# Attention's value products: one 512-column product for the probabilities' high plane, and two adds per tile on VectorE

## The chip, the cores and the metric

The kernel runs on one core of one Trainium2 chip. The metric is the device time of one execution in microseconds (us). A tile is 128 rows of the activations.

## The reference

The input x is 4 batches of 2048 tokens with 256 features, float32. Three steps follow each other, each on layer-normalised x and added to x:

```
x = x + 0.5 * ffn(layernorm(x))
x = x + attention(layernorm(x))        # causal, one head of 256
x = x + 0.5 * ffn(layernorm(x))

attention: Q = z Wq, K = z Wk, V = z Wv
           weights = softmax(causal(Q K^T / sqrt(256)))
           out = weights V
ffn:       gate, up: 256 -> 704; h = silu(gate) * up; down: 704 -> 256,
           with blockwise FP4 quantisation of both operands of each product
```

## The kernel before

x stays in SBUF for the whole kernel (`x_sb`, 64 tiles of 256 columns). The stages are the first FFN, attention, the second FFN. Each engine's program is written out in its own order, and engines meet through counting semaphores. [...]

Attention goes through 16 tiles per batch and 4 batches. The index i is a tile of queries within its batch. It attends to i+1 blocks of 128 keys. Work is staged in slots s; in slot s TensorE makes the scores of tile s (`pe_scores`, L1839), the weighted values of tile t = s - 3 (`pe_pv`, L1851) and one of four auxiliary product groups that prepare a coming group of keys and queries: the query side (L1817) and the values (L1824). The batch's last three tiles fall into the first three slots of the next batch.

For the scores VectorE (`dve_softmax`) adds the causal mask to the diagonal block (L1351), takes the row maximum in chunks of up to 512 columns (L1353, L1356) and makes the exp's bias (L1358). ScalarE makes exp twice: as the float16 high plane (L913) and as float32 with the row sum (L904). GpSimd subtracts them to the low plane (L636). Both planes are transposed by DMA on the SyncE queue (L475, L476) into `pT[color][plane]`, blocks of 128x128.

`pe_pv(b, i)` (L1843 on) waits for the transposed high plane. It takes the products of all key blocks with the high probabilities, once against the values' high plane and once against their low plane, then waits for the transposed low plane and takes its products with the values' high plane. All accumulate in 256 columns of one PSUM bank, the last one signals `pv`. The values of a block lie in `vs[:, block, plane, :]`, the two planes of 256 columns side by side.

`ps_o` names the output banks: 6, 2 and 7. `out_bank` takes bank 2 for tiles 0 and 2 of a batch, bank 7 for the very last tile, bank 6 for all others. Before `pe_pv` writes a bank it waits (L1875) on `o_add` for the tile that last used it.

`dve_attention_add(b, i, col)` (L1360 on) makes the reciprocal of the row sum (L1365), scales it to a factor (L1367), waits for `pv` and adds factor x PSUM to the tile of `x_sb` in place (L1371); this signals `o_add`. `dve_slot` sets its place on VectorE: before the slot's low-plane subtraction for slots 0 and 2 of a batch, after it up to slot 8, and at the slot's end, after the statistics for later tiles (L1295, L1307) and the normalised z (L1322), beyond slot 8. ScalarE copies each auxiliary product group as a high plane (L896) and VectorE makes its low plane (`dve_aux_lo`, L1340), which frees the auxiliary bank; two such banks alternate in slots 0 to 8, later there is one.

In the last batch the slots from 7 on also hold the preparation of the second FFN, and its first gate and up products (L1804) stand between the last tiles' value products. The adds of the last two tiles are placed in the second FFN's first pairs (`dve_edge_pair`), whose down products (L1763) wait for `o_add`.

Of the kernel before, what the change touches and what calls it, by code (L numbers as in the profile page):

```python
# [5 lines left out]
def macaron_block_kernel(nc, x_in, wq_in, wk_in, wv_in, wg_in, wu_in, wd_in, out):  # L6
# [8 lines left out]
    ALU, ACT, AX = mybir.AluOpType, mybir.ActivationFunctionType, mybir.AxisListType  # L15

    P = 128
    B, T, D = x_in.shape
# [9 lines left out]
    GT = 4  # L28
# [34 lines left out]
    with ctx:  # L63
# [3 lines left out]
        def sem(name):  # L67
            return ctx.enter_context(nc.semaphore(name))
# [24 lines left out]
        def carve(cols, dt=f32):  # L93
            words = cols if dt in (f32, i32) else (cols + 1) // 2
            words += -words % 8
            v = arena[:, at[0]:at[0] + words]
            at[0] += words
            assert at[0] <= ARENA, at[0]
            return (v if dt == f32 else v.bitcast(dt))[:, 0:cols]
# [10 lines left out]
        xs = carve(2 * XB)  # L110
# [24 lines left out]
        vs = carve(NS * GT * 2 * D, f16).rearrange("p (t l d) -> p t l d", l=2, d=D)  # L135
# [7 lines left out]
        pT = {c: [carve(P_CAP[c] * P, f16).rearrange("p (k r) -> p k r", r=P) for _ in range(2)] for c in (1, 3, 0, 2)}  # L143
# [4 lines left out]
        smax, rrec, ofac = (carve(1) for _ in range(3))  # L148
# [48 lines left out]
        ps = ctx.enter_context(nc.psum_tensor("ps", [P, 8, 512], f32))  # L197
# [3 lines left out]
        ps_dn = [ps[:, 6 + u, 0:D] for u in range(2)]  # L201
        ps_m = ps[:, 7, :]
        ps_s = ps[:, 0:6, :].rearrange("p a c -> p (a c)")
        ps_o = [ps[:, k, 0:D] for k in (6, 2, 7)]
        ps_a, ps_b = ps[:, 7, :], ps[:, 5, :]
        ps_a0 = [ps[:, k, :] for k in (1, 2, 4, 5)]

# [36 lines left out]
        pT_hi, pT_lo = ({c: sem(f"prob_{n}_landed_{c}") for c in P_CAP} for n in ("hi", "lo"))  # L244
        z_T, pv = sem("z_T_landed"), sem("pv_product")
        o_rec, o_fac, o_add = sem("rowsum_inverse"), sem("out_factor"), sem("attention_added")
        keys_z, keys_v = sem("keys_z_copied"), sem("keys_v_copied")
        stored = sem("stored")

# [84 lines left out]
        def color(i):  # L334

            i %= TB
            return (1, 3)[i] if i < 2 else i % 3

        def landed(b, i):

            b, i = (b + i // TB, i % TB)
            same = [k for k in range(TB) if color(k) == color(i)]
            return (b * len(same) + (same.index(i) + 1)) * 16
# [7 lines left out]
        def out_bank(b, i):  # L351

            if b == B - 1 and i % TB == TB - 1:
                return 2
            return 1 if i % TB in (0, 2) else 0
# [20 lines left out]
        def key_slot(c, i):  # L376

            return NS - 1 if c == 0 and i % TB < GT else c
# [667 lines left out]
        V = nc.vector  # L1046
# [134 lines left out]
        def dve_last_add(i):  # L1181

            dve_attention_add(B - 1, i, ((B - 1) * TB + i) * D)
# [176 lines left out]
        def dve_attention_add(b, i, col):  # L1360

            q = b * TB + i

            V.wait_ge(p_exp, q + 1)
            V.reciprocal(rrec, rsum[i % 4]).then_inc(o_rec, 1)  # L1365
            V.wait_ge(o_rec, q + 1)
            V.tensor_scalar(ofac, rrec, cst[:, C_V:C_V + 1], None, ALU.mult).then_inc(o_fac, 1)  # L1367
            V.wait_ge(o_fac, q + 1)
            V.wait_ge(pv, q + 1)
            xs = x_sb[:, bass.ds(col, D)]  # L1370
            V.scalar_tensor_tensor(xs, ps_o[out_bank(b, i)], ofac, xs, ALU.mult, ALU.add).then_inc(o_add, 1)  # L1371

        def dve_slot(b, s, last=False):
            g, q, t = b * NG + s // GT, b * TB + s, s - LAG
# [5 lines left out]
            def add_part():  # L1380
                if t >= 0:
                    dve_attention_add(b, t, (b * TB + t) * D)
# [460 lines left out]
        def pe_pv(b, i):  # L1843

            nc.tensor.wait_ge(pT_hi[color(i)], landed(b, i))
            steps = [(k, pl, vl) for pl, vls in ((0, (0, 1)), (1, (0,))) for k in range(i + 1) for vl in vls]
            for s, (k, pl, vl) in enumerate(steps):
                if s == 2 * (i + 1):
                    nc.tensor.wait_ge(pT_lo[color(i)], landed(b, i))
                vt = key_slot(k // GT, i) * GT + k % GT  # L1850
                m = nc.tensor.matmul(ps_o[out_bank(b, i)], pT[color(i)][pl][:, k, :], vs[:, vt, vl, :], start=(s == 0),  # L1851
                                     stop=(s == len(steps) - 1))
            m.then_inc(pv, 1)

        def pe_slot(b, s, last=False):
# [16 lines left out]
            def weighted_values():  # L1872
                if t >= 0:
                    if added_before(b, t) >= 0:
                        nc.tensor.wait_ge(o_add, added_before(b, t) + 2)  # L1875
                    if out_bank(b, t) == 2:
                        nc.tensor.wait_ge(aux_lo, B * NG * GT)
                    if t % GT == 0:
                        nc.tensor.wait_ge(aux_lo, (b * NG + t // GT + 1) * GT)
                    if t == GT:  # L1880
                        nc.tensor.wait_ge(keys_v, b * 16 + 16)
                    pe_pv(b, t)
# [123 lines left out]
```

## Time and profile before

| | |
|---|---|
| device time, median of 3 runs | 1204.92 us (1203.48 to 1205.08) |
| the profiled execution's own time: its span, first to last instruction | 1201.5 us |
| TensorE busy | 1158.2 us, 96% |
| VectorE busy | 966.5 us, 80% |
| ScalarE busy | 798.8 us, 66% |
| GpSimd busy | 519.6 us, 43% |
| value products (L1851) | 1632, 188.7 us |
| adds of the result (L1371) | 64, 31.0 us |

The profile is of one execution. PE is TensorE's matmul, PEld its weight load, which can run beside a matmul; DVE is VectorE, ACT ScalarE, POOL GpSimd, SP SyncE. L12 is line 12 of the kernel. A busy time is the union of the instructions' intervals; a matmul's recorded duration includes its way through the array, so that consecutive matmuls overlap, and their cost is read from start to start. In a timeline a row gives the start in us, the duration in us, the engine, line and operation, what is written and read, the count of merged instructions, and in brackets the engine's idle time before it with what ended it. Attention lies between about 404 and 858 us.

### The profile page before, as it was taken

To read this page: it belongs to the slowest core of one execution; us is meant where nothing else is said; L and a number is where in the kernel's file an instruction comes from. 1 tells how busy PE (TensorE), PEld (TensorE's weight loads), DVE (VectorE), ACT (ScalarE), POOL (GpSimd) and SP (SyncE) were. 2 spreads that over 40 slices of the span, in tenths; PEclk is the share of its full clock that TensorE was granted. 3 is DMA by queue.
4 is the path that set the end of the run, shared out by engine and by line. 5 is a ranking of instruction groups with operands and counts; after the bars stand their busy time and mean duration, and the time that the engine had idled before them with its cause. 6 is when DMAs were issued, how large, how long until landed. Compare 5 with 4: busy or idle time off the path is not lost.

```text
span 1201.5 us, 23958 instructions
## 1 busy us (share of the span) xinstructions
PE 1158.2 (96%) x7707; PEld 750.2 (62%) x7707; DVE 966.5 (80%) x2813; ACT 798.8 (66%) x1574; POOL 519.6 (43%) x532
## 2 busy tenths in 40 slices
PE   4899999999999999999999999999999999999997
PEld 2365665665665666776676667666666666666664
DVE  8989999999998776566548655663899999999996
ACT  7888788888875365344535443765677887788862
POOL 2454454454452154435444444444444444444431
PEclk9999999999999999999999999999999999999999
DMA  7555555565563465646566655757256555555565
GB/s 190 114 110 111 114 116 107 119 125 113 113 113 73 108 118 100 128 93 123 93 124 113 110 100 117 108 102 108 54 105 121 119 112 109 119 116 117 110 114 116
DMA packets 463264, 134.44 MB, mean 112 GB/s; under 512 B 441808, under 2 KB 462416, under 8 KB 463184
## 3 DMA queue, kind: packets, MB, share of 16 engines
q1 hardware_dynamic: 462096, 132.44, 57.4%
q10 hardware_dynamic: 1088, 1.05, 0.3%
q8 instruction: 36, 0.59, 0.2%
q14 instruction: 44, 0.36, 0.1%
HBM read 11.34 MB, written 8.39 MB: 16 GB/s over the span
## 4 chain that ended last, share of the span: by engine, by line
PE 60%; DVE 4%; issue 2%; ACT 1%; DMA 1%; POOL 0%; DVEq 0%; ACTq 0%; POOLq 0%
PE ps L1804 19%; PE ps L1851 13%; PE ps L1839 13%; PE ps L1763 10%; PE ps L1817 3%; PE ps L1824 3%; DMA arena<-arena 1%; DVE arena L1353 1%; DVE arena L1340 0%; ACT arena L904 0%; DVE arena L1169 0%; DVE arena L1135 0%; DVE x_sb L1179 0%; ACT arena L896 0%; DVE arena L1322 0%
## 5 line engine op out<-in xcount | busy, mean ns | idle before, releaser
L1804 PE MATMUL ps<-wguT,arena 128*128 128x512 f16 (+1 forms) x2304 | 481.4, 364 | 5.7 <-DMA wguT<-arena 2.5
L1804 PEld LDWEIGHTS ps<-wguT,arena 128*128 128x128 f16 x2304 | 225.6, 98 | 228.2 <-issue 5.1
L1763 PE MATMUL ps<-wdT,arena 128*128 128x256 f16 x2176 | 260.1, 274 | 12.8 <-DMA arena<-arena 9.1
L601 POOL TENSOR_TENSOR arena<-arena 128x704 f32<-128x704 f32 x128 | 193.2, 1509 | 171.3 <-DVE arena L1121 170.9
L1763 PEld LDWEIGHTS ps<-wdT,arena 128*128 128x128 f16 x2176 | 210.8, 98 | 58.8 <-DVE x_sb L1179 17.2
L636 POOL TENSOR_TENSOR arena<-arena 128x128 f16<-128x128 f32 (+7 forms) x64 | 143.9, 2248 | 207.6 <-ACT arena L904 122.5
L913 ACT ACTIVATE arena<-ps,arena,cst 128x128 f16<-128x128 f32 (+7 forms) x64 | 80.4, 1257 | 171.5 <-DVE arena L1358 171.4
L1851 PE MATMUL ps<-arena 128*128 128x256 f16 x1632 | 188.7, 273 | 1.7 <-DVE x_sb L1371 1.6
L1839 PE MATMUL ps<-arena 128*128 128x512 f16 (+3 forms) x960 | 187.1, 347 | 1.1 <-ACT arena L904 1.1
L786 ACT ACTIVATE arena<-ps,cst 128x704 f32<-128x704 f32 x128 | 107.8, 842 | 104.0 <-PE ps L1804 81.4
L1851 PEld LDWEIGHTS ps<-arena 128*128 128x128 f16 x1632 | 158.7, 98 | 27.0 <-DVE x_sb L1371 2.7
L1108 DVE SCALAR_TENSOR_TENSOR arena<-ps,cst,arena 128x704 f32<-128x704 f32 x128 | 120.8, 943 | 51.3 <-PE ps L1804 24.9
L1839 PEld LDWEIGHTS ps<-arena 128*128 128x128 f16 x960 | 90.9, 98 | 88.4 <-ACT arena L904 2.3
L590 POOL TENSOR_TENSOR arena<-arena 128x512 f32<-128x512 f32 x64 | 68.8, 1075 | 167.7 <-DVE arena L1059 167.7
L793 ACT ACTIVATE arena<-arena 128x704 int16<-128x704 f32 x128 | 100.5, 786 | 48.2 <-POOL arena L601 46.8
L1353 DVE TENSOR_REDUCE arena<-ps 128x1 f32<-128x512 f32 (+3 forms) x160 | 96.1, 608 | 24.0 <-PE ps L1839 21.8
L1169 DVE TENSOR_TENSOR arena<-arena 128x1408 f16<-128x1408 f16 x128 | 114.1, 892 | 1.3 <-issue 0.6
L1112 DVE TENSOR_REDUCE arena<-arena 128x44 f32<-128x704 f32 x128 | 112.0, 875 | 0.1
L799 ACT ACTIVATE arena<-arena 128x704 f16<-128x704 int16 x128 | 100.2, 783 | 2.4
L1340 DVE SCALAR_TENSOR_TENSOR arena<-ps,arena 128x512 f16<-128x512 f32 x64 | 43.8, 686 | 60.2 <-ACT arena L896 60.1
L904 ACT ACTIVATE arena<-ps,arena,cst 128x128 f32<-128x128 f32 (+7 forms) x64 | 80.0, 1250 | 9.6 <-POOL arena L636 9.6
L1371 DVE SCALAR_TENSOR_TENSOR x_sb<-ps,arena,x_sb 128x256 f32<-128x256 f32 x64 | 31.0, 484 | 61.2 <-PE ps L1851 59.7
(131 smaller groups left out, 1340.2 us busy)
## 6 DMA issues: line engine op xcount, KB each, us to landing
out_dram<-x_sb SPq DMA_DIRECT2D x32, 256.0 KB, 2.7
x_sb<-in_L_attn_x_dram SPq DMA_DIRECT2D x30, 256.0 KB, 3.2
arena<-arena SPq DMA_TRANSPOSE x384, 3.5
arena<-arena SPq DMA_DIRECT2D x8, 256.0 KB, 2.7
arena<-arena SPq DMA_DIRECT2D x4, 512.0 KB, 3.0
arena<-in_L_ffn_w_down_dram SPq DMA_DIRECT2D x1, 704.0 KB, 6.0
arena<-in_L_ffn_w_up_dram SPq DMA_DIRECT2D x1, 640.0 KB, 4.8
x_sb<-in_L_attn_x_dram ACTq DMA_DIRECT2D x2, 256.0 KB, 5.7
```

Of the source, the lines that this page charges most:

```text
L601: g.tensor_tensor(hy[u].rearrange("p (j b) -> p b j", j=BL), h[u].rearrange("p (b j) -> p b j", j=BL), hri[u].unsqueeze(2).to_broadcast([P ...
L636: nc.gpsimd.tensor_tensor(pq[k][1][:, 0:w], prob[:, 0:w], pq[k][0][:, 0:w], ALU.subtract).then_inc(p_lo, 1)
L786: nc.scalar.activation(sg[u], ps_gate[u], ACT.Silu, scale=cst[:, C_G:C_G + 1]).then_inc(h_silu, 1)
L793: nc.scalar.activation(hn[u], hy[u], ACT.Copy, scale=CELLS, bias=-0.5).then_inc(h_n, 1)
L1108: V.scalar_tensor_tensor(h[u], ps_up[u], cst[:, C_U:C_U + 1], sg[u], ALU.mult, ALU.mult).then_inc(h_h, 1)
L1112: V.tensor_reduce(ham[u], h[u].rearrange("p (b j) -> p b j", j=BL), axis=AX.X, op=ALU.max, apply_absolute_value=True).then_inc(h_amax, 1)
L1169: V.tensor_tensor(hq[u].rearrange("p (l j b) -> p l j b", l=2, j=BL), hc[u].rearrange("p (j b) -> p j b", j=BL).unsqueeze(1).to_broadcast( ...
L1353: m = V.tensor_reduce(scmax[:, c:c + 1], ps_s[:, c0 + c * GW:c0 + end], axis=AX.X, op=ALU.max)
L1763: i = nc.tensor.matmul(ps_dn[w % 2], hT[w][:, c * P:(c + 1) * P], wdT[:, k, :], start=(s == 0), stop=(s == len(DOWN_STEPS) - 1))
L1804: i = nc.tensor.matmul(psf[:, 1536 * u + lo:1536 * u + hi], xv[:, u, xl, kt, :], wguT[:, wl, lo // P:hi // P, kt, :], start=(s == 0), stop ...
L1839: m = nc.tensor.matmul(ps_s[:, c0:c0 + w], y[:, k, yl, qc:qc + P], zT[:, k, zl, k0:k0 + w], start=(s == 0), stop=(s == KT * 3 - 1))
L1851: m = nc.tensor.matmul(ps_o[out_bank(b, i)], pT[color(i)][pl][:, k, :], vs[:, vt, vl, :], start=(s == 0), stop=(s == len(steps) - 1))
```

## The change

The high plane's two products of a key block become one: the 128x128 block of high probabilities is the stationary operand, and both value planes, 512 columns, are the moving one. The result fills a whole PSUM bank: its first half holds high x high, its second half high x low. The low plane's product of 256 columns still goes into the first half. VectorE then adds the first half to x with the factor and, after a wait for that, the second half; only this signals `o_add`.

```
-        ps_o = [ps[:, k, 0:D] for k in (6, 2, 7)]
+        ps_o = [ps[:, k, :] for k in (6, 2, 7)]
...
+        o_half = sem("attention_first_half_added")
...
             xs = x_sb[:, bass.ds(col, D)]
-            V.scalar_tensor_tensor(xs, ps_o[out_bank(b, i)], ofac, xs, ALU.mult, ALU.add).then_inc(o_add, 1)
+            o = ps_o[out_bank(b, i)]
+            V.scalar_tensor_tensor(xs, o[:, 0:D], ofac, xs, ALU.mult, ALU.add).then_inc(o_half, 1)
+            V.wait_ge(o_half, q + 1)
+            V.scalar_tensor_tensor(xs, o[:, D:2 * D], ofac, xs, ALU.mult, ALU.add).then_inc(o_add, 1)
...
             nc.tensor.wait_ge(pT_hi[color(i)], landed(b, i))
-            steps = [(k, pl, vl) for pl, vls in ((0, (0, 1)), (1, (0,))) for k in range(i + 1) for vl in vls]
-            for s, (k, pl, vl) in enumerate(steps):
-                if s == 2 * (i + 1):
+            o = ps_o[out_bank(b, i)]
+            for pl in range(2):
+                if pl:
                     nc.tensor.wait_ge(pT_lo[color(i)], landed(b, i))
-                vt = key_slot(k // GT, i) * GT + k % GT
-                m = nc.tensor.matmul(ps_o[out_bank(b, i)], pT[color(i)][pl][:, k, :], vs[:, vt, vl, :], start=(s == 0),
-                                     stop=(s == len(steps) - 1))
+                n = (2 - pl) * D
+                for k in range(i + 1):
+                    vt = key_slot(k // GT, i) * GT + k % GT
+                    m = nc.tensor.matmul(o[:, 0:n], pT[color(i)][pl][:, k, :],
+                                         vs[:, vt, :, :].rearrange("p l d -> p (l d)")[:, 0:n],
+                                         start=(pl == 0 and k == 0), stop=(pl == 1 and k == i))
             m.then_inc(pv, 1)
```

## Rows read from the trace of the kernel before

**Rows 1.** The page's head: span, busy time and share of each engine.
```profile
span 1201.5 us, 23958 instructions
...
PE 1158.2 (96%) x7707; PEld 750.2 (62%) x7707; DVE 966.5 (80%) x2813; ACT 798.8 (66%) x1574; POOL 519.6 (43%) x532
```

**Rows 2.** Busy time by windows, 412 to 858 us: start:end, length, engines.
```profile
412.00:858.00 446.00, 441.89 (x3150) 303.14 (x3149) 281.10 (x826) 228.61 (x332) 202.32 (x138) 1.00 0.59 106
```

**Rows 3.** The page's costliest groups: busy us, mean ns | idle before, releaser.
```profile
L1851 PE MATMUL ps<-arena 128*128 128x256 f16 x1632 | 188.7, 273 | 1.7 <-DVE x_sb L1371 1.6
...
L1851 PEld LDWEIGHTS ps<-arena 128*128 128x128 f16 x1632 | 158.7, 98 | 27.0 <-DVE x_sb L1371 2.7
...
L1371 DVE SCALAR_TENSOR_TENSOR x_sb<-ps,arena,x_sb 128x256 f32<-128x256 f32 x64 | 31.0, 484 | 61.2 <-PE ps L1851 59.7
```

**Rows 4.** Timeline of TensorE, third batch: start us, us, instructions.
```profile
648.96 2.75 PE L1839 MATMUL ps<-arena 128*128 128x512 f16 x12
651.55 1.80 PE L1851 MATMUL ps<-arena 128*128 128x256 f16 x15
653.19 1.46 PE L1817 MATMUL ps<-arena,m_sb 128*128 128x512 f16 x6
```

**Rows 5.** Timeline of VectorE, end of the second batch.
```profile
611.20 0.48 DVE L1371 SCALAR_TENSOR_TENSOR x_sb<-ps,arena,x_sb 128x256 f32<-128x256 f32 x1 [1.18 <-PE ps L1851]
...
624.78 0.48 DVE L1371 SCALAR_TENSOR_TENSOR x_sb<-ps,arena,x_sb 128x256 f32<-128x256 f32 x1 [1.72 <-PE ps L1851]
```

**Rows 6.** Timeline of TensorE, same stretch: tiles 13 and 15.
```profile
611.74 4.76 PE L1851 MATMUL ps<-arena 128*128 128x256 f16 x42 [0.33 <-DVE x_sb L1371]
...
625.47 5.40 PE L1851 MATMUL ps<-arena 128*128 128x256 f16 x48
```

**Rows 7.** Timeline of VectorE, second batch, slots 3 to 8.
```profile
527.16 0.21 DVE L1367 TENSOR_SCALAR arena<-arena,cst 128x1 f32<-128x1 f32 x1
527.41 0.48 DVE L1371 SCALAR_TENSOR_TENSOR x_sb<-ps,arena,x_sb 128x256 f32<-128x256 f32 x1
...
531.67 0.69 DVE L1340 SCALAR_TENSOR_TENSOR arena<-ps,arena 128x512 f16<-128x512 f32 x1
...
540.23 0.69 DVE L1353 TENSOR_REDUCE arena<-ps 128x1 f32<-128x512 f32 x1 [0.63 <-PE ps L1839]
541.52 0.30 DVE L1351 TENSOR_TENSOR ps<-ps,mask 128x128 f32<-128x128 f32 x1 [0.60 <-PE ps L1839]
...
547.05 0.69 DVE L1353 TENSOR_REDUCE arena<-ps 128x1 f32<-128x512 f32 x1 [0.32 <-PE ps L1839]
...
548.63 0.68 DVE L1340 SCALAR_TENSOR_TENSOR arena<-ps,arena 128x512 f16<-128x512 f32 x1
```

**Rows 8.** Timeline of TensorE, second batch: auxiliary groups of slots 6 and 9.
```profile
532.53 1.47 PE L1824 MATMUL ps<-wv_sb,arena 128*128 128x256 f16 x12
...
549.37 1.47 PE L1817 MATMUL ps<-arena,m_sb 128*128 128x512 f16 x6
```

**Rows 9.** Timeline of VectorE, the same place in the first and last batch.
```profile
430.00 0.69 DVE L1353 TENSOR_REDUCE arena<-ps 128x1 f32<-128x512 f32 x1 [0.52 <-PE ps L1839]
...
766.21 0.69 DVE L1353 TENSOR_REDUCE arena<-ps 128x1 f32<-128x512 f32 x1 [1.33 <-PE ps L1839]
```

**Rows 10.** Timeline of VectorE, last batch, slots 11 and 12.
```profile
796.42 0.48 DVE L1371 SCALAR_TENSOR_TENSOR x_sb<-ps,arena,x_sb 128x256 f32<-128x256 f32 x1
796.82 1.88 DVE L1353 TENSOR_REDUCE arena<-ps 128x1 f32<-128x512 f32 x3
```

**Rows 11.** Timeline of TensorE, last batch.
```profile
803.22 2.77 PE L1839 MATMUL ps<-arena 128*128 128x512 f16 x12 [0.86 <-ACT arena L904]
...
828.46 4.76 PE L1851 MATMUL ps<-arena 128*128 128x256 f16 x42 [0.65 <-DVE x_sb L1371]
```

**Rows 12.** Busy time by windows, 900 to 940 us, second FFN.
```profile
900.00:940.00 40.00, 40.00 (x263) 25.48 (x261) 37.33 (x110) 33.62 (x81) 18.67 (x22) 1.00 0.59 118
```

## The prediction

> **What bounds the kernel now.** I read the head of the page first: TensorE is busy for 96% of a span of 1201.5 us and VectorE for 80% [rows 1]. An average over three stages says little about one, so the attention stage comes next, by the busy times of its stretch: of 446 us TensorE is busy 441.9 and VectorE 281.1 [rows 2]. So TensorE is full there and VectorE has 165 us of idle time, and the questions are what a product of TensorE costs, and whether VectorE's idle time lies where new work falls. The page's costliest groups give the parts: 1632 value products of 256 columns (L1851), as many weight loads of 98 ns, and 64 adds of 484 ns (L1371) [rows 3]. Then the timelines of TensorE and VectorE, side by side. They show attention as a chain of TensorE work that breaks at a few places, and the breaks end at a VectorE or ScalarE instruction.
>
> **What it removes: products.** Tile i has i+1 key blocks, so a batch has 1+2+...+16 = 136 blocks and four batches have 544 (1632 / 3). Each block takes three 256-column products now and takes one of 512 and one of 256 afterwards. The columns stay: 768 per block. What goes is one product's fixed cost and one weight load. Twelve 512-column products start at 648.96 and what follows starts at 651.55: 2.59 / 12 = 215.8 ns each. Fifteen 256-column products take 651.55 to 653.19: 1.64 / 15 = 109.3 ns each [rows 4]. A pair costs 218.6 ns, the merged product 215.8, the saving is 2.8 ns, times 544 = 1.5 us. The weight load that goes (98 ns) already fits beside a product of 109.3 ns, so its 53 us lie beside other work and are worth nothing. Bounds for the 544: nothing saved at one end (0 us), and at the other each weight load exposed in full (544 x 98 ns = 53 us). Dearer than now is excluded, since the 512-column products of the scores already run at 215.8 into full banks. I take 1.5 us, the value of rows with these very widths.
>
> The Trainium skill speaks to this twice, in "TensorE: Matmul & The Clock Gate", Back-to-back issue gap: it puts a product at N/2.4 + 2.5 ns in isolation, and calls a sustained stream of load and product pairs at N=512 a matter of about 131 ns each. By the first an estimate of the saving is 544 x 2.5 = 1.4 us; by the second, against 218.6 ns for the pair, it is an estimate of 48 us. The trace agrees with the first (215.8 ns) and not with the second.
>
> **What it adds: a second add per tile, 64 in all.** Each reads 128x256 of PSUM and adds into the same x_sb, and it waits for the first. The existing add takes 484 ns [rows 3]. A dependent successor on VectorE starts about 0.04 us after its predecessor's end: L1367 starts at 527.16 and lasts 0.21, the add starts at 527.41 [rows 7]. So the attention_added signal comes 0.48 + 0.04 = 0.52 us later per tile. Bounds: 0.40 us, if the dependence cost nothing (after the add at 796.42 the next, independent instruction starts 0.40 later [rows 10]), and 0.69 us, what the nearest longer instruction of the kind (512 columns, L1340) lasts [rows 7]. I take 0.52. That is 33 us of VectorE work, against 165 us idle. Most lands where VectorE waits for TensorE or ScalarE and costs nothing. It costs where something on TensorE is due at once:
>
> *Tile 13 of each batch.* The product group of tile 13 needs the output bank that tile 12 has just filled, with only six 128-column products in between (none in the last batch). In the third batch the add starts at 611.20 as tile 12 ends, and TensorE has idled 0.33 us when it goes on at 611.74 [rows 5, 6]; in the last it idles 0.65 at 828.46 [rows 11]. The add is wholly exposed: 4 x 0.52 = 2.1 us.
>
> *Tile 15 of the first three batches.* The add of tile 14 starts at 624.78 and ends at 625.26; TensorE starts tile 15 at 625.47, straight after the scores, without idle time [rows 5, 6]. The signal comes at 625.78 instead, and with 0.06 to the first product (as from 611.68 to 611.74) this is 625.84: 0.37 late, rounded to 0.4 since TensorE's weight load then has no lead, 3 x 0.4 = 1.2 us. In the last batch FFN products lie in between.
>
> *Tiles 3 to 9, where slots are short.* Here VectorE is nearly full. The first add (527.41) pushes the z scaling, the next softmax and the low plane at 531.67, which ends at 532.36; TensorE's value projection, which must have that bank empty, starts at 532.53 [rows 7, 8]. With 0.52 more it is about 0.4 late. Up to the low plane at 548.63, for which the projection at 549.37 already waits (ends at 549.31), five adds have come in, 2.60 us. VectorE can swallow only its idle time: 0.63 + 0.60 + 0.32 = 1.55 us in the second batch [rows 7, 8]. So TensorE is 1.05 late there, the 0.4 included. The third batch repeats the pattern: 1.05 again. The first has 0.52 in place of 0.63 [rows 9], so 1.44 in all: 1.16. The last has no statistics to make for a next batch and 1.33 us idle at 766.21 [rows 9] on top of the 0.63 and 0.60, so all but the first 0.4 is swallowed. Sum: 1.16 + 1.05 + 1.05 + 0.4 = 3.7 us. In the longer slots VectorE idles far more than 0.52 each time, as 1.72 ahead of the add at 624.78 [rows 5], and the lag is gone.
>
> *One exp in the last batch.* FFN preparation fills VectorE around the add at 796.42; three maxima follow without idle time, then the exp, and TensorE idles 0.86 for it at 803.22 [rows 10, 11]. One add more: 0.5 us.
>
> What is queued behind the new wait on VectorE is the next softmax's maxima, the statistics or a low plane; those are the items just counted. The probabilities' transposes on the SyncE queue wait for value products of an earlier tile and for GpSimd, and every idle time of TensorE named here ends at VectorE or ScalarE, none at a DMA, so I let a shift of half a microsecond stay in the three-tile lag and cost nothing; without that cover it would be up to 0.52 per tile group again, which the cascade below prices. The two last adds fall into the second FFN's start; TensorE is full in that stage (40.00 of 40 us) [rows 12], so it gives back nothing of what attention loses. I count nothing for these two adds, as other products of TensorE lie beside them; bare they would be 2 x 0.52 = 1.0 us.
>
> The Trainium skill has a rule against the change, in "VectorE: DVE Perf Modes", Rules for kernel authors: keep the count of instructions down, not the semaphores, because each pays its pipeline flush. The rows have both: 0.40 us from start to start without a dependence, 0.52 by my estimate with one. By the rule alone the semaphore would be free and the terms would shrink by a quarter.
>
> **The sum.** -1.5 + 2.1 + 1.2 + 3.7 + 0.5 = +6.0 us on the profiled execution, whose own time the page gives as its span, 1201.5, so 1207.5. The median of the runs is 1204.92, 3.4 above it; that part is outside the span and stays. Forecast: 1210.9 us, slower by 0.5%.
>
> **The rivals.**
> Absorbed lag: VectorE's order lets the short slots swallow the adds, and only the exposed ones at the batch ends pay. For it: VectorE is idle for 165 us. Against it: the idle pieces between the first add and 548.63 are listed and too small. -1.5 + 2.1 + 1.2 = +1.8: 1206.7.
> Cascade: the lag in the short slots also makes exp and so the scores two tiles on late, and the low-plane copies that ScalarE releases; each short-slot delay then counts twice. For it: the idle time at 803.22 ends at an exp, and that exp at VectorE [rows 10, 11]. Against it: nowhere else do the rows show TensorE waiting for an exp, and the scores need the exp of two tiles before. +6.0 + 3.7 = +9.7: 1214.6.
> The other side, faster: the 256-column stream is held by its weight loads, 98 of 109.3 ns [rows 3, 4], and a 512-column product escapes that. It acts in every pair of tiles' products, up to 98 ns x 544 = 53 us, less the 7.5 us of adds: 45.5 us faster, 1159.4; it decides the sign from 7.5 / 544 = 14 ns a pair on. This is also where the Trainium skill's 131 ns would lead. Against it: the score products show 215.8 ns with the same loads.
> That the merge is not what runs (a product cut in two again) would cost the 1.5 us: 1212.4, inside my forecast's range.
>
> **How the numbers follow.** Forecast 0.62 (its own range 1208.5 to 1213), absorbed 0.16, cascade 0.15, faster stream 0.04, other 0.03. A measurement can tell about 0.2%, 2.4 us, from no change. The absorbed case is within that; a tenth of the forecast's mass may fall under it as well if the adds are 0.40. Faster by over 0.2%: 0.05; within: 0.13; slower: 0.82. Range for 8 in 10: 1206.3 to 1214.
>
> **What would show it.** In the changed profile: 544 products of 512 and 544 of 256 columns at L1851's successor, at 216 and 109 ns spacing; 128 adds of 484 ns, the second 0.52 after the first; TensorE idle ahead of tile 13 of 0.85 us (1.2 in the last batch); about 0.4 ahead of tile 15; waits for the low plane ahead of the projections of tiles 6 and 9; VectorE's busy time up by 64 x 0.484 = 31 us; both FFN stages unchanged. Wrong would be: a saving much over 3 ns a pair, no new idle time in the short slots, or transposes that TensorE now waits for.

## The result and the profile after

| | before | after |
|---|---|---|
| device time, median | 1204.22 us (5 runs, 1203.48 to 1205.08) | 1211.06 us (5 runs, 1209.80 to 1211.41) |
| ratio to before, 95% interval | | 1.005 [1.0040, 1.0061] |
| span of the profiled execution | 1201.5 us | 1208.8 us |
| tile 0's first value product to tile 15's in the last batch | 412.35 to 852.23: 439.88 us | 413.75 to 859.50: 445.75 us |

The change makes the kernel slower by 0.5%: 1211.06 against a forecast of 1210.9 and a range of 1206.3 to 1214.0.

The last row is the measure that I use from here on, "the attention stretch": from TensorE's first value product to the start of the last tile's. It grew by 5.87 us; the forecast's sum was +6.0. The rest of the spans' 7.3 us lies ahead of it, in a stage that the change doesn't touch: the same first FFN brings the stretch's start to anything from 412.05 to 414.91 us among the twelve kernels profiled here. Behind it nothing moved (349.3 us in both; 348.4 to 350.0 among the twelve). Within the stretch one profile is a fine measure: from one tile's first value product to the next tile's, the kernel before and e8, which differ in one place, agree within 0.02 us everywhere else.

The page's head and its rows for the changed lines, changed kernel (TensorE's value products, their weight loads, VectorE's first add):

```profile
span 1208.8 us, 22934 instructions
...
PE 1157.6 (96%) x7163; PEld 696.9 (58%) x7163; DVE 1000.7 (83%) x2877; ACT 798.7 (66%) x1574; POOL 520.3 (43%) x532
...
L1857 PE MATMUL ps<-arena 128*128 128x256 f16 (+1 forms) x1088 | 187.4, 326 | 4.9 <-DVE x_sb L1375 4.9
...
L1857 PEld LDWEIGHTS ps<-arena 128*128 128x128 f16 x1088 | 105.0, 98 | 82.7 <-DVE x_sb L1375 8.4
...
L1373 DVE SCALAR_TENSOR_TENSOR x_sb<-ps,arena,x_sb 128x256 f32<-128x256 f32 x64 | 31.0, 484 | 56.4 <-PE ps L1857 55.0
```

Against [rows 1, 3]: 544 products and weight loads are gone and TensorE is busy 0.6 us less for it. 53 us of weight loads went and bought nothing. VectorE is busy 34 us more, where 31 were forecast; e10 shows where 4 of the 34 come from. What TensorE lost shows in part in the idle time ahead of its value products: 1.7 us before, 4.9 now, and the second add (L1375) ends it.

The timeline of TensorE, changed kernel, second batch and its end, shows the places (in brackets the idle time and what ended it):

```profile
535.91 1.49 PE L1828 MATMUL ps<-wv_sb,arena 128*128 128x256 f16 x12 [0.20 <-DVE arena L1341]
...
553.12 1.47 PE L1821 MATMUL ps<-arena,m_sb 128*128 128x512 f16 x6 [0.43 <-DVE arena L1341]
...
616.01 4.72 PE L1857 MATMUL ps<-arena 128*128 128x512 f16 x28 [0.83 <-DVE x_sb L1375]
...
628.69 1.14 PE L1843 MATMUL ps<-arena 128*128 128x384 f16 x6
630.03 5.37 PE L1857 MATMUL ps<-arena 128*128 128x512 f16 x32 [0.20 <-DVE x_sb L1375]
```

The projection of slot 6 and the one of slot 9 now start 8.48 and 25.69 us after tile 0's products (527.43); before it was 8.13 and 24.97 (from 524.40, [rows 8]). Tile 13 waits 0.83 us where it waited 0.33 [rows 6]. Tile 15 starts 1.34 us after the scores ahead of it, where 0.97 had been enough. The two starts of before that neither [rows 6] nor [rows 8] has, from its timeline of TensorE:

```profile
524.40 0.49 PE L1851 MATMUL ps<-arena 128*128 128x256 f16 x3
...
624.50 1.14 PE L1839 MATMUL ps<-arena 128*128 128x384 f16 x6
```

The delay of tile 15 is 0.37 us and its bracket only 0.20. A bracket counts from the recorded end of the product ahead, and that end lies about 0.16 us behind the point where the next product can start: these scores last 0.33 us each in the record and follow each other every 0.97 / 6 = 0.16.

The timeline of VectorE at tile 0 of that batch, changed kernel, shows the term on which all of this rests, the second add 0.52 us after the first:

```profile
530.43 0.48 DVE L1373 SCALAR_TENSOR_TENSOR x_sb<-ps,arena,x_sb 128x256 f32<-128x256 f32 x1
530.95 0.48 DVE L1375 SCALAR_TENSOR_TENSOR x_sb<-ps,arena,x_sb 128x256 f32<-128x256 f32 x1
531.35 2.21 DVE L1323 TENSOR_SCALAR arena<-x_sb,arena 128x256 f32<-128x256 f32 x4
```

### The profile page after: what moved, and what is told of

Read it like the earlier page. It is cut to its first block, busy times and chain, and to the rows that moved or that the text cites. A ratio compares the mean times of both kernels' runs of the same rounds, so it can differ in the third digit from the quotient of the medians.

```text
span 1208.8 us, 22934 instructions
## 1 busy us (share of the span) xinstructions
PE 1157.6 (96%) x7163; PEld 696.9 (58%) x7163; DVE 1000.7 (83%) x2877; ACT 798.7 (66%) x1574; POOL 520.3 (43%) x532
## 3 DMA queue, kind: packets, MB, share of 16 engines
q10 hardware_dynamic: 1088, 1.05, 0.3%
## 4 chain that ended last, share of the span: by engine, by line
PE 53%; DVE 9%; issue 2%; ACT 1%; DMA 1%; POOL 0%; DVEq 0%; ACTq 0%; POOLq 0%
PE ps L1808 19%; PE ps L1857 12%; PE ps L1767 10%; PE ps L1843 9%; PE ps L1828 2%; PE ps L1821 2%; DVE arena L1354 2%; DVE arena L1341 1%; DMA arena<-arena 1%; DVE x_sb L1373 1%; DVE arena L1296 1%; DVE arena L1323 1%; DVE x_sb L1375 1%; ACT arena L905 1%; ACT arena L897 1%
## 5 line engine op out<-in xcount | busy, mean ns | idle before, releaser
L1857 PE MATMUL ps<-arena 128*128 128x256 f16 (+1 forms) x1088 | 187.4, 326 | 4.9 <-DVE x_sb L1375 4.9
L1857 PEld LDWEIGHTS ps<-arena 128*128 128x128 f16 x1088 | 105.0, 98 | 82.7 <-DVE x_sb L1375 8.4
L1843 PEld LDWEIGHTS ps<-arena 128*128 128x128 f16 x960 | 91.0, 98 | 88.4 <-ACT arena L905 2.4
```

Of the source, the lines that this page charges most:

```text
L1843: m = nc.tensor.matmul(ps_s[:, c0:c0 + w], y[:, k, yl, qc:qc + P], zT[:, k, zl, k0:k0 + w], start=(s == 0), stop=(s == KT * 3 - 1))
L1857: m = nc.tensor.matmul(o[:, 0:n], pT[color(i)][pl][:, k, :], vs[:, vt, :, :].rearrange("p l d -> p (l d)")[:, 0:n], start=(pl == 0 and k = ...
```

## The experiments

My theory: the merge is worth a few ns a block, and the second add costs only where TensorE waits for VectorE at once or VectorE has no idle time left. The rivals: the 512-column product itself costs; every add costs the same; weight loads bind the 256-column stream. "Stretch" is the attention stretch of one profile each, 439.88 us before and 445.75 after; medians and intervals come from timed runs beside the kernel before.

### e1: the merge undone, both adds kept

The edit, shortened:

```
-                for k in range(i + 1):
-                    m = matmul(o[:, 0:n], pT[..][pl][:, k, :], vs[:, vt, both planes][:, 0:n])
+                for k in range(i + 1):
+                    for vl in range(2 - pl):
+                        m = matmul(o[:, vl * D:(vl + 1) * D], pT[..][pl][:, k, :], vs[:, vt, vl, :])
```

> The changed kernel with the merge alone undone: three 256-column products per key block again, high x low into the bank's second half, and still two adds per tile. My theory (the merge is worth 2.8 ns a pair, the adds cost all the rest): 544 x 2.8 ns = 1.5 us slower than the changed kernel, so 7.4 us over the kernel before within attention, and the same idle times of TensorE at the same places. Rival, the 512-column product into a full bank is itself what costs: then this kernel is faster than the changed one. Rival, weight loads bind the 256-column stream: slower than the changed kernel by 14 ns a pair or more, 8 us and up.

Measured: stretch 446.72 us, 0.97 above the changed kernel; median 1211.46, ratio 1.0056 [1.0039, 1.0073]. The idle times are the changed kernel's within 0.04 us. So the 512-column product costs nothing; it gives a little, 0.97 us rather than 1.5. The weight loads bind nothing: 8 us and more were needed for that.

### e2: the merge alone

The edit, shortened; the products of the high probabilities with the values' low plane are made and then left out of the result:

```
-            ...(xs, o[:, 0:D], ofac, xs, ...).then_inc(o_half, 1)
-            V.wait_ge(o_half, q + 1)
-            ...(xs, o[:, D:2 * D], ofac, xs, ...).then_inc(o_add, 1)
+            ...(xs, o[:, 0:D], ofac, xs, ...).then_inc(o_add, 1)
```

> The merge alone: the second half of the bank is never added, so the products high x low are left out of the result. My theory: no new idle time of TensorE, and 1.5 us less than the kernel before in attention, 1202.7 as a median. Rival, part of the loss comes from the 512-column products themselves (later landing, the bank busy longer): at or above the kernel before, up to +6 if they are all of it.

Measured: stretch 438.76 us, 1.12 below the kernel before; median 1203.45, ratio 0.9991 [0.9981, 1.0000]. TensorE's waits are those of before:

```profile
613.42 4.72 PE L1855 MATMUL ps<-arena 128*128 128x512 f16 x28 [0.33 <-DVE x_sb L1373]
```

This row is the timeline of TensorE at tile 13, and 0.33 is what [rows 6] had. The whole loss is the second add's, then. The gain is again below 1.5: 0.32 us in each of the first three batches, where 2.8 ns for each of 136 blocks would make 0.38. The timelines of TensorE, before and then e2, from the projection of slot 9 in the second batch to tile 0 of the third, show what a block gives:

```profile
549.37 1.47 PE L1817 MATMUL ps<-arena,m_sb 128*128 128x512 f16 x6
...
634.63 0.49 PE L1851 MATMUL ps<-arena 128*128 128x256 f16 x3
```

```profile
551.21 1.47 PE L1819 MATMUL ps<-arena,m_sb 128*128 128x512 f16 x6
...
636.19 0.49 PE L1855 MATMUL ps<-arena 128*128 128x512 f16 x2
```

85.26 us became 84.98, which is 0.28 for the 115 blocks of tiles 6 to 15: about 2.5 ns a block. The 21 blocks of tiles 0 to 5 stand ahead of a projection whose start VectorE sets, and gave 0.04. In the last batch the tiles ahead of the wait for exp lose their gain the same way, and that batch gave 0.16 (its last tile's 16 blocks lie behind the stretch).

### e3: a third add

```
+            V.wait_ge(o_two, q + 1)
+            V.scalar_tensor_tensor(xs, o[:, D:2 * D], 0.0, xs, ALU.mult, ALU.add).then_inc(o_add, 1)
```

> The changed kernel with a third add per tile, of the second half times 0.0, waiting for the second add. My theory (an add costs where VectorE has no idle time left): the exposed places cost again 0.52 each (tile 13 in four batches, tile 15 in three: 3.6 us), and in the short slots, where the second add has used up the idle time, all five adds now cost in full: 3 x 2.6 = 7.8 us and 1 to 2 us in the last batch. Together 12 to 14 us over the changed kernel, 18 to 20 over the one before. Rival, each add costs the same wherever it stands: 7.4 us more than the changed kernel, 13.3 over the one before.

Measured: stretch 459.63 us, 19.75 above before and 13.88 above the changed kernel; median 1224.41, ratio 1.0164 [1.0147, 1.0181]. The third add costs more than twice the second (6.8 us without the merge). An equal price for each would have been 7.4 by the forecast and 6.8 by what the second one measured. The third add is even the shorter one: with a number for its factor in place of a column it lasts 0.425 us (L1378), so it moves what is behind it by 0.46 and not 0.52. New waits stand in the short slots, as in the timeline of TensorE, third add, second batch:

```profile
540.61 1.48 PE L1831 MATMUL ps<-wv_sb,arena 128*128 128x256 f16 x12 [0.70 <-DVE arena L1342]
...
550.78 1.80 PE L1860 MATMUL ps<-arena 128*128 128x512 f16 x10 [1.23 <-DVE x_sb L1378]
...
559.63 1.47 PE L1824 MATMUL ps<-arena,m_sb 128*128 128x512 f16 x6 [0.88 <-DVE arena L1342]
```

Between them tile 4's products now wait for the add of tile 3 (1.23), which neither kernel had. It is the wait for the output bank that tile 13 has, now in a short slot. This is the reading's strongest support: the price of an add is set by the idle time left for it.

### e4: a second instruction without the dependence

The edit, shortened:

```
-            V.wait_ge(o_half, q + 1)
-            ...(xs, o[:, D:2 * D], ofac, xs, ...).then_inc(o_add, 1)
+            ...(o[:, D:2 * D], o[:, D:2 * D], ofac, other_x, ...).then_inc(o_add, 1)
```

> The changed kernel with a second VectorE instruction that doesn't depend on the first and doesn't wait: it adds another tile's x to the bank's second half and writes it back to that half, so the products high x low are left out of x. My theory: it starts 0.40 us after the first instead of 0.52, and each exposed 0.12 comes back: 7 x 0.12 = 0.8 at the batch ends, and up to 5 x 0.12 = 0.6 in the short slots of each of three batches; 2 to 2.7 us less than the changed kernel. Rival, by the page's rule in the Trainium skill (VectorE: DVE Perf Modes, The DRAIN you can't avoid) that the semaphore costs nothing extra: the start stays at 0.52 and the time with it.

Measured: stretch 442.57 us, 3.18 below the changed kernel; median 1206.95, ratio 1.0017 [1.0007, 1.0026]. The timeline of VectorE, this kernel:

```profile
530.67 0.48 DVE L1373 SCALAR_TENSOR_TENSOR x_sb<-ps,arena,x_sb 128x256 f32<-128x256 f32 x1
531.07 0.48 DVE L1375 SCALAR_TENSOR_TENSOR ps<-ps,arena,x_sb 128x256 f32<-128x256 f32 x1
```

The second instruction starts 0.40 us after the first, for the same duration. So the wait costs 0.12 us each time, here between an instruction and a successor that differs in its destination too. The Trainium skill, "VectorE: DVE Perf Modes", The DRAIN you can't avoid, reports that for a row of tensor copies a semaphore after each costs nothing extra; for this pair the measurement says 0.12 us, and it decides. The destination is not the reason: in the changed kernel, too, an instruction that need not wait, the z scaling, starts 0.40 us after the second add (530.95 to 531.35 above). The 3.18 is above what I expected (2 to 2.7). The excess is a collision between VectorE and GpSimd that this kernel misses; e10 is about it.

### e5, e6 and e7: the change by place

A condition on b and i chooses, tile by tile, between the changed form (512 columns, two adds) and the old one:

```
+        def merged(b, i):
+            return i % TB < 6                                        # e5
+            return i % TB in (12, 14)                                # e6
+            return i % TB in (6, 7, 9, 10, 11, 13, 15) or (i % TB == 8 and b < B - 1)   # e7
```

> The change made only for tiles 0 to 5 of each batch (84 blocks, -0.2 us); all other tiles keep three products and one add. My theory as read from the trace of the changed kernel: about 0.4 us ahead of the value projection of slot 6 in four batches, and 0.4 to 0.6 more by slots 9 and 10 in three: 3.1 us, less 0.2: +2.9 over the kernel before. By the prediction's own term (3.7): +3.5. Rival, the short slots swallow their adds and only the batch ends pay: -0.2.

> The change made only for tiles 12 and 14 of each batch (112 blocks, -0.3 us). My theory: 4 x 0.52 at tile 13 and 3 x 0.37 at tile 15: 3.2, less 0.3: +2.9 over the kernel before, and the short slots unchanged. If the short slots' lag began at the batch ends (rival), this kernel would lose more than 5 us and e5 little.

> The change made only where VectorE has idle time to take the second add: tiles 6, 7, 9, 10, 11, 13, 15 of each batch and tile 8 but in the last (339 blocks). My theory: no new idle time of TensorE, 339 x 2.8 ns = 0.95 us less than the kernel before. Rival, each add costs something wherever it stands (31 adds): 2 to 3 us more than before.

| | stretch | over before | median | ratio, 95% |
|---|---|---|---|---|
| e5, tiles 0 to 5 | 443.32 | +3.44 | 1207.04 | 1.0030 [1.0019, 1.0041] |
| e6, tiles 12 and 14 | 442.80 | +2.92 | 1207.02 | 1.0029 [1.0018, 1.0040] |
| e7, the others | 439.10 | -0.78 | 1203.20 | 1.0000 [0.9991, 1.0009] |

The three sum to +5.58; with about 0.5 for tile 8 of the last batch, which none of them changes, +6.1, against 5.87 for the whole. So the places are nearly independent. The batch ends came out as read (+2.9). The short slots cost 3.44, at the prediction's +3.5 and above the +2.9 that I had read from the changed kernel. But 0.33 of it stands in two single places that no other batch and no other kernel repeats: 0.15 at tile 14 of the first batch, which e5 leaves as it was, and 0.18 at the projection of slot 6 in the third batch. TensorE's timeline of e5 shows the same projection in the second batch and in the third:

```profile
534.16 1.49 PE L1840 MATMUL ps<-wv_sb,arena 128*128 128x256 f16 x12 [0.21 <-DVE arena L1350]
...
645.44 1.48 PE L1840 MATMUL ps<-wv_sb,arena 128*128 128x256 f16 x12 [0.38 <-DVE arena L1350]
```

Without them e5 costs 3.1 and the three with tile 8 make 5.8. That 3.44 met the prediction's 3.5 is luck. In the long slots 31 adds cost nothing that shows: -0.78, where 339 blocks would give -0.85 at 2.5 ns each. The timed runs of e7 can't tell so small a gain from none. The timelines of TensorE at tile 13, first of e6 and then of e5:

```profile
612.76 4.76 PE L1875 MATMUL ps<-arena 128*128 128x256 f16 x42 [0.84 <-DVE x_sb L1385]
```

```profile
613.89 4.76 PE L1875 MATMUL ps<-arena 128*128 128x256 f16 x42 [0.31 <-DVE x_sb L1387]
```

In e6 tile 12 has the second add and tile 13 waits 0.84 us for it, with its own products unchanged; in e5 it waits 0.31 as before. For e7, the timeline of TensorE around the projection of slot 9, second batch:

```profile
547.97 2.13 PE L1875 MATMUL ps<-arena 128*128 128x256 f16 x18
550.15 1.47 PE L1833 MATMUL ps<-arena,m_sb 128*128 128x512 f16 x6
...
554.70 2.44 PE L1870 MATMUL ps<-arena 128*128 128x512 f16 x14
556.97 1.47 PE L1840 MATMUL ps<-wv_sb,arena 128*128 128x256 f16 x12
```

Tile 5 in the old form (x18), the projection as early behind it as before (2.18 us; 2.19 in the kernel before), then tile 6 in the new form (x14) in 2.27 us, where the old form took 2.29.

### e8 and e9: without a loss

Tile 13 of the last batch waited 0.65 us for the add of tile 12 [rows 11] because both use bank 6, while bank 7 has no auxiliary products left there.

```
         def out_bank(b, i):
-            if b == B - 1 and i % TB == TB - 1:
+            if b == B - 1 and i % TB in (TB - 3, TB - 1):
                 return 2
```

> The kernel before, with tile 13 of the last batch put into PSUM bank 7 in place of 6, so that it doesn't wait for the add of tile 12. My theory: TensorE's idle 0.65 us ahead of that tile goes, and nothing else changes: -0.65. Rival: tile 13's transposed probabilities land at about the same time, and the idle time stays with a DMA as its end.

> Both gains of the earlier runs in one kernel: the change only in the tiles with idle VectorE time (e7, measured -0.78 us in attention) and tile 13 of the last batch in bank 7 (e8, -0.82). My theory: they lie at different places, so they add up to -1.6 us, 0.13% under the kernel before. Rival: the two meet in the last batch and part of one is swallowed by the wait for exp (0.86 us ahead of the scores of tile 13); then -1.0 to -1.3.

e8, the kernel before with this one line: stretch 439.06 us, -0.82, and the wait is gone. It is more than the 0.65 of idle time, because that is counted from a recorded end: a product of 256 columns lasts 0.27 us and the next one can start after 0.11 [rows 3, 4], so 0.16 more is given back. This kernel ran once, so its 1202.73 us has no interval. e9, e7 with this line: stretch 438.28, -1.60, which is the sum of the two (TensorE's timeline of e9, tiles 12 and 13 back to back in two forms, the scores' wait for exp still there):

```profile
805.08 2.76 PE L1855 MATMUL ps<-arena 128*128 128x512 f16 x12 [0.88 <-ACT arena L914]
...
825.20 4.42 PE L1875 MATMUL ps<-arena 128*128 128x256 f16 x39
829.46 4.71 PE L1870 MATMUL ps<-arena 128*128 128x512 f16 x28
```

The median is 1203.15 beside 1204.64, ratio 0.9987 [0.9978, 0.9996]. This version is faster than both kernels, than the one before by 0.13%; about half of that is the bank's and not the merge's.

### e10: the z scaling that lasted 2.5 us

```
-            if aux_first(s) and s <= 2 * GT:
+            if aux_first(s) and s < 2 * GT:
                 add_part()
...
-            if aux_first(s) and s > 2 * GT:
+            if aux_first(s) and s >= 2 * GT:
                 add_part()
```

> The changed kernel with VectorE's order turned round in slot 8: the four z scalings first, then the two adds of tile 5. In the changed kernel one of the four scalings lasts 2.46 us in place of 0.41, while GpSimd's low-plane subtraction of 1152 columns runs. My theory: they meet because the second add pushed the scalings 0.5 us and more to the back, and VectorE's scaling waits for GpSimd's instruction; started about 1.4 us earlier, before the adds, all four take 1.37 us together, and TensorE's 0.16 us ahead of the projection of slot 10 is given back in three batches: -0.5 us. Rival: the scaling is slow for another reason in that slot, and stays near 3.4 us.

Before, four scalings took 1.37 us in slot 8. In the changed kernel they take 3.42, as its timelines of VectorE and then GpSimd show:

```profile
554.34 3.42 DVE L1323 TENSOR_SCALAR arena<-x_sb,arena 128x256 f32<-128x256 f32 x4
```

```profile
555.23 2.38 POOL L637 TENSOR_TENSOR arena<-arena 128x1152 f16<-128x1152 f32 x1 [2.40 <-issue]
```

One of the four lasts 2.46 us and ends as GpSimd's subtraction does (557.76 and 557.61). With the scalings ahead of the adds, the same two timelines of e10:

```profile
553.63 1.37 DVE L1323 TENSOR_SCALAR arena<-x_sb,arena 128x256 f32<-128x256 f32 x4
```

```profile
555.89 2.38 POOL L637 TENSOR_TENSOR arena<-arena 128x1152 f16<-128x1152 f32 x1 [2.39 <-issue]
```

They end before it starts and take 1.37 us. From the projection of slot 9 to that of slot 10 TensorE needs 6.83 us in place of 6.99, and the stretch is 445.19, 0.56 below the changed kernel. This kernel, too, ran once (1210.83 us), so the stretch alone carries the 0.56. Its VectorE is busy 4 us less than the changed kernel's (996.8 against 1000.7). In the kernel before, the same pair missed each other by 0.04 us, as its timelines of VectorE and GpSimd show:

```profile
550.07 1.37 DVE L1322 TENSOR_SCALAR arena<-x_sb,arena 128x256 f32<-128x256 f32 x4
```

```profile
551.48 2.38 POOL L636 TENSOR_TENSOR arena<-arena 128x1152 f16<-128x1152 f32 x1 [2.29 <-issue]
```

e4 misses as well (1.37 us), which accounts for about 0.5 of its excess. A shorter meeting of the same kind stands in both kernels, behind the add of tile 0. In the kernel before:

```profile
527.81 2.25 DVE L1322 TENSOR_SCALAR arena<-x_sb,arena 128x256 f32<-128x256 f32 x4
```

```profile
528.75 1.16 POOL L636 TENSOR_TENSOR arena<-arena 128x512 f16<-128x512 f32 x1 [2.01 <-ACT arena L913]
```

The last of those four scalings lasts 1.29 us and ends 0.15 us after the subtraction. Not every VectorE instruction is held: in e10 the second add, which reads PSUM and x_sb, takes its usual time while GpSimd's subtraction runs (555.89 to 558.27):

```profile
555.88 0.48 DVE L1375 SCALAR_TENSOR_TENSOR x_sb<-ps,arena,x_sb 128x256 f32<-128x256 f32 x1
```

## Why the prediction was right

*The time, 1210.9.* It stands 0.2 us from the measured median, and that closeness is luck. The sum belongs to the stretch and was +6.0 for 5.87. The forecast put the whole 3.4 us between the median and the profiled span of the kernel before outside the span. But an execution's device time lies only 1.8 us above its own span (1210.66 and 1208.8 for the profiled one of the changed kernel), and the rest is that executions of one kernel differ by 1.6 us. In the changed kernel the same distance was 2.2, and the span came out 1.3 above the forecast 1207.5, as its stretch begins 1.4 us later than the one before. The two cancelled.

*What bounds the kernel.* Right. Every later start of TensorE in attention ends at a VectorE instruction, as e3 to e6 show by moving them.

*The products, -1.5 us.* The mechanism was right, the size was off: 1.12 us with no second add (e2), 0.97 with it (e1). The step that failed is the price of 2.8 ns, read from two short stretches (about 2.5 in e2), and the multiplication by all 544 blocks. What is saved ahead of a start that VectorE or ScalarE sets is lost in part or in whole; per batch 0.32 remained of 0.38, and 0.16 in the last. The rule of the Trainium skill, "TensorE: Matmul & The Clock Gate", Back-to-back issue gap, with 2.5 ns fixed per product, lies close to this (an estimate of 0.34 us a batch); the sustained figure of the same section does not, and the rival built on its mechanism is out by e1 and e2.

*The second add, 0.52 us later.* Right to the hundredth (530.43 to 530.95). The lower bound of 0.40 is what e4 measures without the wait.

*Tile 13, 4 x 0.52 = 2.1.* Right: 0.83 for 0.33 in three batches, 1.17 for 0.65 in the last. (The prediction places the rows at 611.20 in the third batch; they are of the second.) *Tile 15, 3 x 0.4 = 1.2.* Right: 1.34 for 0.97, 3 x 0.37 = 1.1. e6 has both together, +2.92 with its share of the merge.

*The short slots, 3.7.* The places were right, the size too high, and something unforeseen hid a part of that. The changed kernel has 3.2: 0.48 + 3 x 0.37 at the projections of slot 6, 3 x 0.35 more at those of slot 9, and 3 x 0.17 by tile 7 from the collision of e10, which no step of the prediction had. Without the collision it is 2.6, 1.0 under the forecast. The step that failed is the sum of VectorE's idle time. By the projection of slot 9 I had TensorE 1.05 us late in the second batch; it was 0.72. VectorE's idle time that the adds swallowed was counted as the profile prints it, 0.63 + 0.60 + 0.32. But an instruction that need not wait starts 0.08 to 0.09 before the recorded end of the one before it, so each swallowed wait is worth that much more. The rows of VectorE, changed kernel, where a wait of 0.60 had stood [rows 7], show it:

```profile
544.58 0.68 DVE L1354 TENSOR_REDUCE arena<-ps 128x1 f32<-128x512 f32 x1
545.18 0.29 DVE L1352 TENSOR_TENSOR ps<-ps,mask 128x128 f32<-128x128 f32 x1
```

From start to start this is 0.60, where it was 1.29: 0.69 swallowed, not 0.60. Three such places make 0.26 of the 0.33. Another 0.05 went at the z scalings behind the add of tile 0, which meet GpSimd's subtraction in both kernels (e10) and end only 0.47 us later (6.13 after tile 0's first product, 5.66 before). The last batch stayed at 0.36 against 0.4.

*The exp in the last batch, 0.5.* The size was right and the path wrong, so this term, too, came out by luck. TensorE's wait for exp stayed (0.88 for 0.86 in [rows 11]), and the time went to a wait ahead of tile 9's products, for the add of tile 8, which I had not listed. The timeline of TensorE, changed kernel:

```profile
803.88 3.42 PE L1857 MATMUL ps<-arena 128*128 128x512 f16 x20 [0.59 <-DVE x_sb L1375]
...
810.13 2.76 PE L1843 MATMUL ps<-arena 128*128 128x512 f16 x12 [0.88 <-ACT arena L905]
```

FFN preparation puts that add 4 us behind its products, and it had been just in time. In the kernel before it ends at 796.90 [rows 10], and TensorE's timeline has tile 9 0.06 later, the distance that tile 13 keeps when it waits:

```profile
796.96 3.45 PE L1851 MATMUL ps<-arena 128*128 128x256 f16 x30
```

So what delays this add delays TensorE; the exp is late by the same 0.5, but so is TensorE.

*The second FFN and the transposes.* Nothing comes back and nothing is added; behind the stretch both kernels need 349.3 us, and no DMA ends a wait of TensorE in it.

*The rivals.* "Absorbed lag" (+1.8) is out: e5 alone loses over 3. "Cascade" (+9.7) is out: with the second add every wait for an exp stays within 0.06 us of what it was, and what a third adds at tile 4 (e3) is a wait for the output bank. The faster stream and a product cut in two again are out by e1 and e2. So the sum was right within 0.2 us with errors of both signs in it: 0.4 us too much gain from the products and 0.5 of collision not seen, against about 1.0 too much cost in the short slots.

Left open: adding the bank's second half already while the low plane's products run would take one add from the waits of tiles 13 and 15. It was not tried.

## What to carry to other kernels

Merging two products that share their stationary operand saved 2.5 ns each here, where the columns stay the same, so ask what it hands to the next engine: here the 1.1 us saved on TensorE was paid for with 64 VectorE instructions. An engine that is idle for a third of a stage still has stretches without room; list its idle pieces between the first new instruction and the next point where the bound engine waits for it, and count each piece from start to start, not from recorded end. Where a change pays in some places and costs in others, make it only in the first: 31 of the 64 adds were free (e7), and a wait for a bank can be removed with a free bank (e8).

## What the runs showed of the hardware

A VectorE instruction of scaling float32 from SBUF to SBUF lasted 2.46 us in place of 0.41 when it met a GpSimd instruction on float32 in SBUF, and ended 0.15 us after that one; started 1.4 us earlier it took 0.41 again (e10). The Trainium skill, "SBUF — State Buffer", Terms, has a port pair that VectorE and GpSimd take exclusively, for a whole instruction; the trace agrees. An add that reads PSUM beside x_sb took its usual 0.48 us during such an instruction (e10). That a change of half a microsecond on VectorE set off such a meeting, 0.04 us away before, I had not expected. And a wait between two neighbouring VectorE instructions cost 0.12 us, 0.52 against 0.40 from start to start.
